# Attention scores in row tiles of 64, one tile for even heads and one for odd heads

**Trace summary.** One profiled execution on the slowest core, in us unless ns is written; L12 is line 12 of the kernel. 1 busy time (PEld: TensorE's weight loads), 2 busy tenths in 40 slices (PEclk: granted clock), 3 DMA queues, 4 the chain that ended last, 5 costly groups with the idle time before them and its releaser, 6 DMA issues. The chain is left out here.

```text
span 3669.4 us, 60922 instructions
## 1 busy us (share of the span) xinstructions
PE 3002.7 (82%) x19480; PEld 2149.4 (59%) x19480; DVE 2216.7 (60%) x5286; ACT 1842.6 (50%) x3454; POOL 1552.5 (42%) x1721
## 2 busy tenths in 40 slices
PE   5999999999966564399999319999999999996575
PEld 3666666666655454399999314555555555555464
DVE  4676766676744343444444547777777777774465
ACT  2555555555632231266666325666565565662144
POOL 5364545454436666388888520011011011013456
PEclk8999999999977777699999658999999999995588
DMA  4556565655425554488888972222222222213432
GB/s 108 108 120 108 120 108 119 108 120 108 91 92 173 170 174 163 125 143 144 142 145 145 234 218 46 67 66 60 68 63 58 72 63 56 68 42 132 142 98 87
DMA packets 297166, 410.23 MB, mean 112 GB/s; under 512 B 37534, under 2 KB 243871, under 8 KB 287648
## 3 DMA queue, kind: packets, MB, share of 16 engines
q1 hardware_dynamic: 238880, 317.43, 36.3%
q0 software_dynamic: 57984, 88.91, 12.1%
HBM read 214.31 MB, written 189.27 MB: 110 GB/s over the span
## 5 line engine op out<-in xcount | busy, mean ns | idle before, releaser
L467 ACT ACTIVATE l_probs<-l_ps_exp 128x512 f32<-128x512 f32 (+1 forms) x1792 | 958.7, 568 | 711.8 <-PE l_ps_exp L340 701.0
L317 PE MATMUL l_ps_max<-l_k_stack,l_q_stack 126*128 126x512 f32 (+3 forms) x2048 | 776.0, 409 | 66.4 <-DMA l_k_stack<-l_k_stacked 24.9
L641 DVE TENSOR_REDUCE l_row_max<-l_ps_max 128x1 f32<-128x512 f32 x1024 | 683.4, 686 | 239.1 <-PE l_ps_max L317 217.3
L340 PE MATMUL l_ps_exp<-l_q_stack,l_k_stack 128*128 128x512 f32 (+3 forms) x2048 | 733.0, 400 | 10.3 <-ACT l_probs L467 9.9
L317 PEld LDWEIGHTS l_ps_max<-l_k_stack,l_q_stack 126*128 126x128 f32 x2048 | 400.6, 197 | 366.5 <-DVE l_row_max L641 249.4
L364 PE MATMUL l_ps_o<-l_probs,l_v_ones 128*32 128x512 f32 (+3 forms) x4096 | 477.1, 539 | 19.2 <-POOL l_probs L690 9.9
L340 PEld LDWEIGHTS l_ps_exp<-l_q_stack,l_k_stack 128*128 128x128 f32 x2048 | 380.0, 196 | 186.1 <-ACT l_probs L467 95.1
L717 POOL TENSOR_TENSOR l_x_residual<-l_x_residual,l_b_out 128x1024 f32<-128x1024 f32 x32 | 76.1, 2379 | 758.3 <-DMA l_x_residual<-x 758.3
L1735 POOL DMA_INDIRECT e_sorted_rows<-e_x_rows,e_positions x256 | 268.6, 1049 | 166.3 <-issue 142.2
L690 POOL TENSOR_SCALAR_AFFINE_SELECT l_probs<-l_probs 128x384 f32<-128x384 f32 (+1 forms) x512 | 196.9, 410 | 317.6 <-ACT l_probs L467 317.4
L2050 POOL DMA_INDIRECT e_sum<-e_y_tile,e_x_tile x181 | 280.5, 1550 | 66.1 <-issue 50.4
(11 more groups left out here) (313 smaller groups left out, 7022.0 us busy)
## 6 DMA issues: line engine op xcount, KB each, us to landing
l_q_stack<-l_q_stacked SPq DMA_DIRECT2D x384, 128.0 KB, 4.5
e_x_tile<-e_sorted_rows SPq DMA_DIRECT2D x272, 138.0 KB
l_q_stacked<-l_q_parts SPq DMA_DIRECT2D x32, 1024.0 KB, 5.3
l_k_stack<-l_k_stacked SPq DMA_DIRECT2D x192, 128.0 KB, 6.1
l_x_to_turn<-x SPq DMA_DIRECT2D x32, 512.0 KB, 5.9
l_k_stacked<-l_k_parts SPq DMA_DIRECT2D x16, 1024.0 KB, 5.2
l_x_residual<-x SPq DMA_DIRECT2D x32, 512.0 KB, 5.7
x<-l_y_out SPq DMA_DIRECT2D x32, 512.0 KB, 4.6
```

What stands on the lines that cost most here:

```text
L317: mm = pe.matmul(m_ps[:, m_bank(part), col:col + w], qs[0:MAX_ROW, hm, qb * P:(qb + 1) * P], kr, start=True, stop=not causal)
L340: mm = pe.matmul(e_ps[:, e_bank(s, bk), col:col + w], kr, qs[:, s, q0:S], start=True, stop=True)
L467: act.activation(probs[:, g % 2, j, c * S:c * S + width[c]], e_ps[:, e_bank(s, c), 0:width[c]], ACT.Exp, scale=SCALE).then_inc(e_exped, 1)
L641: dve.tensor_reduce(col, m_ps[:, m_bank(part), :], AX.X, ALU.max).then_inc(m_reduced, 1)
```

**Old kernel.**

- median of three runs: 3654.15 us (3651.32 to 3655.94)
- profiled execution, its own time: 3671.12 us
- its span in the trace: 3669.4 us
- mean granted clock of TensorE: 0.895
- TensorE matmuls, weight loads, VectorE, ScalarE, GpSimd: busy share of the span: 82%, 59%, 60%, 50%, 42%
- max matmuls of the causal attention, first to last: about 60 to 1003 us
- max matmuls of the second attention, first to last: about 2203 to 3282 us

**Task.**

```python
scores = jnp.einsum('bhqd,bhkd->bhqk', q, k) * scale        # 512 x 512 for each head
scores = jnp.where(causal, scores, jnp.finfo(jnp.float32).min)   # first attention only
ex = jnp.exp(scores - jnp.max(scores, axis=-1, keepdims=True))
attn = ex / (jnp.sum(ex, axis=-1, keepdims=True) + 1e-08)   # second attention: a plain softmax
o = jnp.einsum('bhqk,bhkd->bhqd', attn, v)
...
x = _layernorm(x + o @ w_out + b_out)
```

**Patch.** A stack has 64 rows instead of 128: 48 rows of data, 14 of zeros in Q's, and the maxima in rows 62 and 63. Even heads lie in partitions 0 to 63, odd heads in partitions 64 to 127, two heads side by side in one column range, so that a score matmul uses one half of the array's rows. The shared key of the second attention is written to both halves. Loads of a group's stack are four transfers for each of Q and K instead of three, of the same bytes in all (two parts that lie side by side are one transfer of 32 partitions); the maxima go by four transfers instead of two, and the columns of `row_max` are ordered by halves. The mask, the transposes, the projections and the products with V are as before.

```diff
-MAX_ROW = P - 2
+ROW_TILE = P // 2
+MAX_ROW = ROW_TILE - 2
...
+    def rows_of(head, n):
+        return slice(head % 2 * ROW_TILE, head % 2 * ROW_TILE + n)
+
+    def max_at(head, qb):
+        group, j = divmod(head, GH)
+        return (group * GH + j % 2 * 2 + j // 2) * TB + qb
...
-        qs = sb("q_stack", [P, H, S], F32R)
-        ks = sb("k_stack", [P, H if causal else 2, S], F32R)
+        qs = sb("q_stack", [P, H // 2, S], F32R)
+        ks = sb("k_stack", [P, H // 2 if causal else 2, S], F32R)
...
-                                kr = ks[0:MAX_ROW, hm, 0:w] if causal else ks[0:MAX_ROW, par if bm is b else 1 - par, :]
-                                mm = pe.matmul(m_ps[:, m_bank(part), col:col + w], qs[0:MAX_ROW, hm, qb * P:(qb + 1) * P],
+                                r = rows_of(hm, MAX_ROW)
+                                kr = ks[r, hm // 2, 0:w] if causal else ks[r, par if bm is b else 1 - par, :]
+                                mm = pe.matmul(m_ps[:, m_bank(part), col:col + w], qs[r, hm // 2, qb * P:(qb + 1) * P],
                                                kr, start=True, stop=not causal)
...
-                            kr = ks[:, s if causal else par, kb * P:(kb + 1) * P]
+                            r = rows_of(s, ROW_TILE)
+                            kr = ks[r, s // 2 if causal else par, kb * P:(kb + 1) * P]
...
-                            mm = pe.matmul(e_ps[:, e_bank(s, bk), col:col + w], kr, qs[:, s, q0:S], start=True, stop=True)
+                            mm = pe.matmul(e_ps[:, e_bank(s, bk), col:col + w], kr, qs[r, s // 2, q0:S], start=True, stop=True)
...
-                                for r in range(2):
-                                    sp.dma_start(qs[MAX_ROW + r:MAX_ROW + r + 1, gt * GH:(gt + 1) * GH, :].bitcast(F32),
-                                                 mh[:, r, :].bitcast(F32)).then_inc(max_landed, DMA)
+                                for half in range(2):
+                                    heads = GH // 2 * TB
+                                    for r in range(2):
+                                        row = half * ROW_TILE + MAX_ROW + r
+                                        sp.dma_start(qs[row:row + 1, gt * GH // 2:(gt + 1) * GH // 2, :].bitcast(F32),
+                                                     mh[half * heads:(half + 1) * heads, r, :].bitcast(F32)
+                                                     ).then_inc(max_landed, DMA)
...
-            for n, (rq, rk) in enumerate(((0, 0), (0, 1), (1, 0))):
-                for dram, stack, r in ((q_dram, qs, rq), (k_dram, ks, rk))[:2 if causal else 1]:
-                    sp.dma_start(stack[n * HD:(n + 1) * HD, hs, :].bitcast(F32),
-                                 dram[bass.ds(b + 1, 1), r, :, hs, :].rearrange("o d h t -> (o d) h t")
+            for dram, stack, at_row, both_at in ((q_dram, qs, 0, HD), (k_dram, ks, 2 * HD, 0))[:2 if causal else 1]:
+                for half in range(2):
+                    row, heads = half * ROW_TILE, slice(gt * GH + half, (gt + 1) * GH, 2)
+                    sp.dma_start(stack[row + both_at:row + both_at + 2 * HD, to, :].bitcast(F32),
+                                 dram[b + 1, :, :, heads, :].rearrange("r d h t -> (r d) h t")
                                  ).then_inc(stack_landed[gt], DMA)
+                    sp.dma_start(stack[row + at_row:row + at_row + HD, to, :].bitcast(F32),
+                                 dram[b + 1, 0, :, heads, :]).then_inc(stack_landed[gt], DMA)
```

More of the change, by code:

```diff
@@ L304, in row_scores @@
                             if hm % GH == 0 and blocks[0] == 0:
-                                pe.wait_ge(stack_landed[hm // GH], (bm + 1) * (6 if causal else 3) * DMA)
+                                pe.wait_ge(stack_landed[hm // GH], (bm + 1) * (8 if causal else 4) * DMA)
                                 if not causal and hm == 0:
-                                    pe.wait_ge(ks_landed, (bm + 1) * 3 * DMA)
+                                    pe.wait_ge(ks_landed, (bm + 1) * 6 * DMA)
                             for qb in blocks:
@@ L329, in exp_scores @@
                             if i == 0 and j == 0:
-                                pe.wait_ge(max_landed, (b * GROUPS + g + 1) * 2 * DMA)
+                                pe.wait_ge(max_landed, (b * GROUPS + g + 1) * 4 * DMA)
                             bk, col, q0, kb = parts[i]
@@ L485, in body @@
                                 act.wait_ge(qk_evac, (b + 2) * NQ)
-                                at(act, ks_landed, (b + 1) * 3 * DMA)
+                                at(act, ks_landed, (b + 1) * 6 * DMA)
                                 act.activation(k_parts[:, 0], kf[:], ACT.Copy).then_inc(k_hi, 1)
@@ L557, in other_work @@
                                 dve.wait_ge(mx_turned, G + 1)
-                                at(dve, max_landed, G * 2 * DMA)
+                                at(dve, max_landed, G * 4 * DMA)
                                 mt = x1_ps[0:GH * TB, 0, 0:P]
@@ L637, in body @@
                                 n = (bm * H + hm) * NM + part
-                                col = mx[:, hm * TB + qb:hm * TB + qb + 1]
+                                col = mx[:, max_at(hm, qb):max_at(hm, qb) + 1]
                                 if not causal:
@@ L645, in body @@
                                     scores = m_ps[:, m_bank(part), 0:3 * P].rearrange("p (i k) -> p i k", k=P)
-                                    dve.tensor_reduce(blocks[:, hm, :], scores, AX.X, ALU.max).then_inc(m_reduced, 1)
+                                    dve.tensor_reduce(blocks[:, max_at(hm, 0) // TB, :], scores, AX.X, ALU.max).then_inc(m_reduced, 1)
                                 elif qb >= 2:
@@ L778, in body @@
                                 at(sp, e_scored, b * H * NE)
-                                for n, r in enumerate((0, 1, 0)):
-                                    sp.dma_start(ks[n * HD:(n + 1) * HD, 1 - par, :].bitcast(F32),
-                                                 k_parts[:, r, :].bitcast(F32)).then_inc(ks_landed, DMA)
+                                for half in range(2):
+                                    for n, r in enumerate((0, 1, 0)):
+                                        row = half * ROW_TILE + n * HD
+                                        sp.dma_start(ks[row:row + HD, 1 - par, :].bitcast(F32),
+                                                     k_parts[:, r, :].bitcast(F32)).then_inc(ks_landed, DMA)
                         if s in (5, 7, 11, 15) and exists(b + 1):
@@ L789, in body @@
                             at(sp, e_scored, (b * H + gt * GH + GH) * NE)
-                            hs = slice(gt * GH, (gt + 1) * GH)
-                            for n, (rq, rk) in enumerate(((0, 0), (0, 1), (1, 0))):
-                                for dram, stack, r in ((q_dram, qs, rq), (k_dram, ks, rk))[:2 if causal else 1]:
-                                    sp.dma_start(stack[n * HD:(n + 1) * HD, hs, :].bitcast(F32),
-                                                 dram[bass.ds(b + 1, 1), r, :, hs, :].rearrange("o d h t -> (o d) h t")
+                            to = slice(gt * GH // 2, (gt + 1) * GH // 2)
+                            for dram, stack, at_row, both_at in ((q_dram, qs, 0, HD), (k_dram, ks, 2 * HD, 0))[:2 if causal else 1]:
+                                for half in range(2):
+                                    row, heads = half * ROW_TILE, slice(gt * GH + half, (gt + 1) * GH, 2)
+                                    sp.dma_start(stack[row + both_at:row + both_at + 2 * HD, to, :].bitcast(F32),
+                                                 dram[b + 1, :, :, heads, :].rearrange("r d h t -> (r d) h t")
                                                  ).then_inc(stack_landed[gt], DMA)
+                                    sp.dma_start(stack[row + at_row:row + at_row + HD, to, :].bitcast(F32),
+                                                 dram[b + 1, 0, :, heads, :]).then_inc(stack_landed[gt], DMA)
                         if s == 5 and exists(b - 1):
```

**After the run.** Run time went up by 12.0%.

The changed kernel takes 4094.84 us (median of four runs, 4078.55 to 4116.94) against 3655.05 us: a ratio of 1.1203, with a 95% interval of 1.1173 to 1.1233. It is 440 us slower and outside the predicted range.

A forecast was written before the change was run, and what follows sets the result against it. TensorE was taken to bound both attentions. From 3654 us, 92 us (second attention) and 50 us (causal pair) came off and 92 us for changes of rows came on: about 3604 us, range 3440 to 3790 us.

The forecast's parts named there:

- What bounds the causal attention: Causal attention: TensorE is the bound, busy 94% of a stretch, with VectorE busy 68% there.
- Side by side: Max and exp matmuls in opposite halves may run together; causal attention: one pair, 0.2 us per head, 50 us won.
- The clock: Both attentions: a lower granted clock, from matmuls without partner idling half the array, would come on top; no size given.
- the other side: Slower case: eight changes at full 0.09 us cost the causal attention 184 us, kernel about 3696 us; slower chance 0.43.
- The price of a change of rows: Causal attention: half of 0.09 us for each change between half and full rows, adding 92 us over 256 heads.
- More changes than eight: Causal attention: eight changes between half and full rows for each head were counted, and no changes elsewhere.
- The second attention: Second attention: three pairs per head could save 184 us; half counted, 92 us, since VectorE frees the max banks.
- The transfers: Loads: same bytes moved and a short PE wait behind them, so nothing was counted.

**Why the prediction was wrong.**

**The main cause.** The loss lies in the causal attention (943 to 1386 us, 443 more); the second attention gives 11 us back. The largest part, by the estimate below, is TensorE's granted clock, which fell from 0.99 to 0.76 there, once score matmuls used half the rows; the next is the change between half and full rows around each mask matmul. Each of the two was made alone. With full-row scores and a mask matmul of 64 rows, so changes of rows and nothing else, the causal attention took 1116 us at 0.99 (173 us more). With half-row scores and a mask matmul in the same half, so without these changes, it took 1001 us at 0.85 (58 us more). Together they cost 443, 212 more than the sum of the two.

What the clock is worth is an estimate. Five matmuls of a head took 1.88 us at the half level and 1.18 at the full one, 1.6 times as long, the changes in it included. A mean clock of 0.76 between the levels 0.50 and 1.00 means 48% of 1386 us, 665 us, at the half level, which at 1.6 would have taken some 416 us: 249 us lost to the clock. With half rows and no changes around the mask, 0.85 means 30% of 1001 us and some 113 us. So the clock fell further where half-row scores and changes of rows came together, and this is some 136 of the 212 us. Why it fell further is open, since the changes did not lower it when the scores had full rows; the remaining 76 us were not isolated. Part of them may be lost overlap: in the run without the changes three exp matmuls started beside max matmuls in most heads, in the changed kernel one.

**What bounds the causal attention: right.** TensorE was the bound, and with the change it is busy all of the time. VectorE's busy time rose by 35 us and ScalarE's by 13, far from 443.

**Side by side: right, in the causal attention in size too.** The prediction gave the one pair of an exp and a max matmul 0.2 us for each head. In the trace the two start at the same moment, and the mask comes 0.43 us after them (516.70 to 517.13). With full-row scores and the same changes of rows it came 0.62 us after the first of the two (503.88 to 504.50). The pair is worth 0.19 us at full clock, some 49 us over 256 heads.

**The clock: the failed step.** The prediction named a lower granted clock as something that would "come on top" on the other side, and gave it no time, in the sum or in the range. By the estimate above it is 249 us in the causal attention, half of the 491 us between 3604 and 4095 us. The clearest evidence that idle rows lower it is the second attention with max and exp matmuls kept in the same half, so that none runs beside another: the same matmuls as before, a step of 0.24 us from one to the next at full clock, TensorE busy 98% of the time, half the rows at work in the scores. The granted clock was 0.65 instead of 0.96, and the stretch took 1565 us instead of 1079. With pairs it was 0.91. With full-row scores and all the changes of rows around the mask it stayed at 0.99, so these changes by themselves did not lower it. The Trainium skill, page "TensorE: Matmul & The Clock Gate", Part 1, says that the gate is set by how busy the engine has been of late. By busy time this trace does not agree: 97% went with a clock of 0.96 before, and 98% with 0.65 when half the rows were idle. The measurement decides.

**The price of a change of rows: mis-sized.** It was read from a place of the trace before where TensorE changes its tiles, the entry into the column tiles of the sums, as 0.09 us, and then halved for the likeliest case, for no reason that a row gave. It measures 0.084 us net with full-row scores at full clock, so the 92 us in the sum should have been 173; the full price was 0.109 us, part of which fell into idle time of TensorE that the changed kernel no longer has. The page "TensorEngine Tiling (Array Packing)" of the Trainium skill, section "Key Properties", says that a change of the tiling mode drains the array; the trace agrees, with 0.10 us more on the way to the mask and 0.11 us more behind it.

**More changes than eight: put at nothing.** The projections and transposes that stand between heads still use all rows, in both attentions, so half-row scores change rows there too. In the second attention before, a transpose came 0.24 us after a max matmul, and the next exp matmul 0.03 us after the last transpose:

```profile
2599.67 0.40 PE L317 MATMUL l_ps_max<-l_k_stack,l_q_stack 126*128 126x512 f32 x1
2599.91 0.60 PE L394 MATMUL l_ps_x<-l_identity,l_x_to_turn 128*128 128x128 f32 x4
...
2604.55 0.27 PE L412 MATMUL l_ps_x<-l_identity,l_row_max 128*16 128x128 f32 x1
2604.58 0.48 PE L340 MATMUL l_ps_exp<-l_q_stack,l_k_stack 128*128 128x512 f32 x1
```

After, it is 0.33 and 0.20 us, behind a pair that starts together:

```profile
3010.89 0.49 PE L328 MATMUL l_ps_max<-l_k_stack,l_q_stack 62*128 62x512 f32 x1
3010.89 0.50 PE L352 MATMUL l_ps_exp<-l_q_stack,l_k_stack 64*128 64x512 f32 x1
3011.22 0.39 PE L328 MATMUL l_ps_max<-l_k_stack,l_q_stack 62*128 62x512 f32 x1
3011.55 0.28 PE L424 MATMUL l_ps_x<-l_identity,l_row_max 128*16 128x128 f32 x1
3011.75 0.50 PE L352 MATMUL l_ps_exp<-l_q_stack,l_k_stack 64*128 64x512 f32 x1
```

Such work follows about 200 of the 256 heads of an attention in the traces; at some 0.25 us each that is an estimate of 50 us in each attention. In the causal one the estimates then make 249 for the clock, 173 and 50 for the changes, less 49 for the pairs: 423 of the 443 us.

**The second attention: 11 us instead of 92.** The three pairs for each head were there. The prediction halved their 184 us because VectorE frees the max banks; TensorE's waits for the row maxima rose by only 15 us (21 to 36). The changes of rows at the projections and transposes (some 50 us) and the clock, 0.91 instead of 0.96, took more. How the rest divides was not isolated. The gain itself is small against its scatter: with only the mask of the causal attention changed, the same second attention took 1051 and 1072 us.

**The transfers: right.** TensorE's wait for the key stacks, 24.9 us before, is 2.9 us after.

**What to carry to other kernels.**

A cost that the old trace shows once at a like place (here the step into other tiles) is to be counted at that price for each time the change makes it, and at every place: the matmuls left at full rows between the changed ones count too. A matmul that mixes tile shapes with its neighbours, like the mask, is to be moved into their shape first: with the mask as two matmuls of half rows the same change cost 2% instead of 12%. When a change leaves part of the array idle in a stretch that TensorE bounds, price the half clock for that stretch before anything else, for here it was worth more than all the steps that were saved. No run with half-row scores was faster than the kernel before; the one stretch that gained, the second attention with three pairs for each head, gained 7 to 28 us of 1079, and with no pair it lost 486. Whether the engines behind the pairs free the banks at that pace decides as well.

**What the runs showed of the hardware that was not expected.**

The granted clock fell with TensorE busy 95% to 100% of the time: to 0.65 in the second attention with all score matmuls in half rows and none beside another, to 0.85 in the causal attention with pairs and no changes of rows around the mask, to 0.76 with both, and not at all (0.99) with changes of rows and full-row scores. In the kernel before, 78 of the 126 or 128 rows held nothing but zeros in Q's stack, and the clock was 0.96 to 0.99: in these runs rows of zeros kept the clock, and rows left out of the matmul did not. A change between matmuls of half and of full rows, which the trace of before did not hold, took 0.084 us net and 0.109 us of TensorE's busy time. With the mask in the half of its head, exp matmuls of the other half started ahead of a max matmul that stands before them in the turns, by 0.02 us (500.56 against 500.58) with two mask matmuls and by 0.20 us (504.49 against 504.69) with one.
